# Graph attention: the order of the score add and the V-row weighting on VectorE

### What is the reference?

```python
score = einsum('ehd,ehd->eh', Q[dst], K[src]) / sqrt(HD)
score = score + relu(efeat @ W1 + b1) @ W2 + b2     # the edge network
m = segment_max(score, dst)
ex = exp(score - m[dst])
alpha = ex / segment_sum(ex, dst)[dst]
out = segment_sum(alpha[:, :, None] * V[src], dst)
```

### What was edited?

The score add (with the copy that wraps the score ring once every four chunks) is put ahead of the weighting of the second half of the preceding chunk's V rows. The operations, their shapes and their waits stay the same.

```diff
                     if before and k % 2 == 0:
                         norm_apply(PASS_VALUE, b - 1)
-                    if value:
-                        weigh(c, kc, 1)
                     if full:
                         add_mlp(g, k)
                         if k == RING - 1:
                             wrap_scores(i)
+                    if value:
+                        weigh(c, kc, 1)
                     if not static or g < CHUNKS:
                         make_narrow(g, k % 2)
                         shift_scores(g, k % 2, ...)
```

### Where does the old version spend its time?

One profiled execution on the slowest core, in us unless ns is written; L12 is line 12 of the kernel. 1 busy time (PEld: TensorE's weight loads), 2 busy tenths in 40 slices (PEclk: granted clock), 3 DMA queues, 4 the chain that ended last, 5 costly groups with the idle time before them and its releaser, 6 DMA issues. The chain is left out here.

```text
span 3110.1 us, 64690 instructions
## 1 busy us (share of the span) xinstructions
PE 2393.2 (77%) x17775; PEld 1893.5 (61%) x17775; DVE 1820.7 (59%) x5197; ACT 1196.2 (38%) x2905; POOL 1665.6 (54%) x1779
## 2 busy tenths in 40 slices
PE   8788888888456555657677775667777799999998
PEld 6444444444455555546566664556666488888887
DVE  4588888887655555556766775676777422111222
ACT  3467677666000000025555553555555311111100
POOL 0677666662477777767777774777777300000000
PEclk9899999998587878778888888998999799999999
DMA  7898778773233333334444442443444222222332
GB/s 236 248 265 260 241 238 233 240 235 106 70 109 111 110 110 110 111 87 128 130 130 130 128 129 83 125 122 114 123 123 123 78 95 101 100 100 100 107 121 89
DMA packets 185890, 435.24 MB, mean 140 GB/s; under 512 B 43235, under 2 KB 89689, under 8 KB 185817
## 3 DMA queue, kind: packets, MB, share of 16 engines
q0 software_dynamic: 93184, 272.74, 29.7%
q1 hardware_dynamic: 89034, 158.35, 15.8%
q10 hardware_dynamic: 3600, 3.28, 0.3%
HBM read 390.51 MB, written 43.70 MB: 140 GB/s over the span
## 5 line engine op out<-in xcount | busy, mean ns | idle before, releaser
L834 POOL DMA_INDIRECT gath<-h_table,idx_slot x1248 | 1208.0, 968 | 371.2 <-issue 342.9
L1425 PE MATMUL banks<-onehot,gath 128*128 128x128 f32 x4992 | 799.7, 327 | 549.5 <-DMA gath<-h_table,idx_slot 521.1
L1425 PEld LDWEIGHTS banks<-onehot,gath 128*128 128x128 f32 x4992 | 740.3, 235 | 620.9 <-DMA gath<-h_table,idx_slot 471.9
L1635 PE MATMUL banks<-gath,misc 128*128 128x256 bf16 x1875 | 515.2, 275 | 0.0
L1635 PE MATMUL banks<-acc,misc 128*128 128x256 bf16 x2500 | 417.5, 276 | 8.4 <-DVE gath L2315 3.2
L2165 DVE TENSOR_SCALAR gath<-w_qkv 128x400 bf16<-128x400 f32 x800 | 283.3, 426 | 3.5
L2051 DVE TENSOR_TENSOR acc<-acc,banks 128x256 f32 x156 | 65.7, 421 | 365.2 <-PE banks L1425 354.9
L1635 PEld LDWEIGHTS banks<-acc,misc 128*128 128x128 bf16 x2500 | 243.4, 98 | 48.9 <-DVE gath L2315 13.6
L832 POOL DMA_INDIRECT rh<-kv_table,idx_slot x208 | 215.9, 1038 | 101.7 <-issue 53.7
L832 POOL DMA_INDIRECT gath<-kv_table,idx_slot x208 | 217.1, 1044 | 92.6 <-issue 57.7
L1960 DVE TENSOR_SCALAR onehot<-iota_f,rel,ew_pad 128x128 f32<-128x128 f32 x832 | 225.8, 360 | 33.0 <-DVE x_rows L2143 18.9
(11 more groups left out here) (242 smaller groups left out, 3668.1 us busy)
## 6 DMA issues: line engine op xcount, KB each, us to landing
misc<-counts SPq DMA_DIRECT2D x75, 800.0 KB, 4.3
counts<-misc SPq DMA_DIRECT2D x25, 800.0 KB, 3.8
gath<-h_table,idx_slot POOLq DMA_INDIRECT x1248
rh<-in_dst_rows SPq DMA_DIRECT2D x106, 128.0 KB
w_qkv<-in_ef_t SPq DMA_DIRECT2D x106, 128.0 KB
q_win<-q_table SPq DMA_DIRECT2D x210, 64.0 KB
rh<-mask_dram SPq DMA_DIRECT2D x424, 8.0 KB
kv_table<-onehot SPq DMA_DIRECT2D x25, 256.0 KB, 2.3
```

The lines of the kernel that those rows point to most:

```text
L834: pool.indirect_dma_start(row_slot[:, k, t, :], None, source, row_index).then_inc(gath_done[k][t // HALF], 16)
L1425: last = nc.tensor.matmul(banks[:, 3 * k + c, 0:P], row_slot[:, k, t, c * P:(c + 1) * P], onehot[:, k, t, :], start=(t == 0), stop=(t == T ...
L1635: last = nc.tensor.matmul(banks[:, slot, 0:D], c_slot[:, slot, c, :], parts[n % 2][j][:, c, :], start=(c == 0 and j == 0), stop=(c == NB - ...
```

### What were the times without the change?

| | before |
|---|---|
| time, median of 3 | 3114.14 us |
| profiled execution, its own time | 3111.94 us |
| its span | 3110.1 us |
| busy TensorE matmul (PE) | 2393.2 us (77%) |
| busy VectorE (DVE) | 1820.7 us (59%) |
| busy GpSimd (POOL) | 1665.6 us (54%) |
| busy ScalarE (ACT) | 1196.2 us (38%) |
| mean granted TensorE clock | 0.891 |

### What did the forecast say?

The attention loop's engines wait for each other, so TensorE's wait for the score add in even chunks was taken as on the path. The sum, 21 x 0.35 = 7.4 us less, gave 3107 us, range 3101 to 3112.

### Faster or slower?

The kernel now needs 0.57% less time.

The changed kernel took 3093.68 us (median of 4 runs, 3092.35 to 3094.19) against 3112.66 us for the kernel before beside it (median of 4, 3108.92 to 3114.28): 19.0 us less. The ratio is 0.9943, with a 95% interval of 0.9929 to 0.9956. The forecast was 3107 us, 3101 to 3112.

A forecast was written before the change was run, and what follows sets the result against it.

The forecast's parts named there:

- the sum: 21 x 0.35 = 7.4 us: Attention stage: TensorE's wait for the score add occurs 21 times, even chunks only; 0.35 us saved each, all on the path.
- The path term: Even chunks: score add ends earlier, transposes fill TensorE's idle time, second-half sums start 0.42 us sooner; counted as 0.35 us.
- ScalarE as the next limit: Even chunks: ScalarE idles only 0.37 us before the exponentials, so the 0.42 us gain was counted as 0.35 us.
- the odd chunks give nothing: Odd chunks: transposes follow the network's products without a wait, and those wait for ScalarE, so the swap gains nothing.
- the other side: ScalarE already binds even chunks; in some 31 others weighting's 0.21 us delay reaches the sums: 6.5 us, 3120.6 us; slower: 0.05.

### Why was the prediction right in direction and wrong in size?

**The main cause.** Of the 14.2 us gained in the steady chunks (16 to 51 of the 52), about 9.2 us came from TensorE's clock and 5.0 us from the shorter path of the scores, by the chunk times of one profile each. Before, TensorE waited 1.07 to 1.14 us in each steady even chunk for the score add, and at the end of seven of those waits its granted clock fell to 0.50, the 1.2 GHz level. The chunks with these falls and the ones behind them took 10.7 us more than chunks of their kind. After the change there was one fall, and 1.5 us by the same count. That the wait brings the falls on was shown in both directions. With the old order and idle products filling the wait, the kernel took 3098.09 us instead of 3109.79, with no fall in the steady chunks and no score earlier. With the new order and the wait put back it took 3111.64 us, with eight falls. The medians give a like division: filling the wait alone gained 11.7 us, and the changed kernel lies another 4.4 us lower, at 3093.68.

The Trainium skill, "TensorE: Matmul & The Clock Gate", Part 1, says that the gate sets the clock by how busy the array has been of late, and that it has two states, 1.2 and 2.4 GHz; the trace agrees, with 0.50 behind the wait and 1.00 on either side. The same part puts the penalty of the first ramp, from the lower to the upper state, at under 1% of a typical kernel's span. The falls here are another case, as they recur inside a loop: they cost 10.7 of 3110.1 us, 0.34%, and yet that is more than half of what this change moved.

**The failed step: "the sum: 21 x 0.35 = 7.4 us".** The sum priced the wait as lost time alone, one chunk at a time, and had no term for what the wait does to the matmuls behind it. That term was the larger one, 9.2 us. It was to be seen in the profile before: in seven of the steady even chunks the query products behind the wait took 1.75 to 2.08 us, against 1.13 us otherwise, and the odd chunks that followed took 12.7 to 14.2 us in place of 11.78. The forecast rested on one even chunk and the odd chunk behind it, and both lay between falls. A smaller part of the miss lies in the starting figure: the forecast counted from 3114.14 us, the median of 3 runs, and 20 later runs of the same kernel gave 3109.79.

**The path term was sound for one chunk.** The forecast was 0.35 us per even chunk, with ScalarE as the next limit. Where nothing interfered the even chunks shrank by 0.44 us (13.02 to 12.58). ScalarE did become the limit: its exponential (L939) started with no wait behind its copies, where it had waited 0.37 us. But in seven of the seventeen even chunks between 16 and 51 the gain was only 0.08 us. In these the normalisation ahead of the add took longer, 0.61 to 0.64 us instead of 0.41, which pushed back the add and the weighting. Timeline of the kernel after, one of them (L832 is the gather that GpSimd issues):

```profile
646.23 0.95 POOL L832 DMA_INDIRECT rh<-kv_table,idx_slot  x1 [1.18 <-PE banks L1393]
...
646.67 0.62 DVE L2143 TENSOR_SCALAR x_rows<-ysum,mv,rec 128x256 f32 x1
...
647.52 0.22 DVE L1983 SCALAR_TENSOR_TENSOR rh<-rh,banks 128x64 f32<-128x64 f32 x1 [0.23 <-DVE x_rows L2143]
...
647.89 0.49 PE L1367 MATMUL banks<-ident,rh 128*64 128x128 f32 x3 [0.33 <-DVE rh L1983]
...
648.93 0.64 PE L1390 MATMUL banks<-rh 128*32 128x256 f32 x8 [0.55 <-DVE rh L1998]
```

The same two steps in the kernel before:

```profile
661.71 0.94 POOL L832 DMA_INDIRECT rh<-kv_table,idx_slot  x1 [1.24 <-PE banks L1393]
...
662.11 0.41 DVE L2143 TENSOR_SCALAR x_rows<-ysum,mv,rec 128x256 f32 x1
```

In all seven the normalisation started 0.42 to 0.45 us behind the start of such a gather and ended 1.06 us behind it, however late it had started; in the steady chunks of the kernel before it started at most 0.405 us behind one and took 0.41 us. This points to GpSimd as what holds the normalisation up, but no run moved the gathers alone, so it is not shown.

So 10 x 0.44 + 7 x 0.08 = 5.0 us, the path's share of the 14.2 us; 17 x 0.35 = 6.0 us was the forecast for the same chunks. With the swap in the even chunks alone the normalisation kept its 0.41 us, all seventeen shrank by about 0.43 us, and the path gave 7.4 us (without what stood behind falls, the steady chunks went from 433.8 to 426.4 us). That this equals the forecast's sum, which was for 21 chunks, is chance. That profile had two falls, which took 3.6 us.

**Right: the odd chunks give nothing.** With the swap there alone the kernel took 3108.36 us against 3109.79, ratio 0.9995 (0.9985 to 1.0005).

**Right: the other side did not come about.** The forecast's opposite case was that in the odd chunks the weighting, which now comes behind the 0.21 us add, would hold up the sums and cost 6.5 us. Counted from the start of the network's products (L1332), the weighting there ended 0.68 to 0.89 us in, after 0.34 to 0.45 before, so it came later by more than the add alone. The sums still started 1.45 us in, as before, and these chunks stayed at 11.78 us.

**Not explained by the change.** In the pair of profiles the first chunk came 3.1 us earlier after than before. In the four other profiles its place lay between these two, 1.6 to 2.3 us ahead of the kernel before, with and without the gain; the kernel with the wait put back also had it early and gained nothing. This is taken as spread between executions, which is not shown. Without it the steady chunks' 14.2 us and the 1.9 us of the chunks ahead of them make 16.1 us, which is also the gain against the 20 later runs of the kernel before.

### What carries over to other kernels?

A wait on TensorE can cost more than its length: look at the granted clock and at the duration of the same matmul in the stretch behind it, over many turns of the loop and not in one or two. Shortening the wait paid twice here; and where the data cannot come sooner, spare products that fill the wait can keep the clock up, which here gave 11.7 us with nothing on the path shortened. In a loop whose kinds of turn alternate, find the kind in which the wait occurs: here the change was worth something only there.

### What did the runs show of the hardware?

- The clock fell behind some of the waits of 1.07 to 1.14 us and not behind others of the same length and place: seven of the seventeen steady even chunks before. In the kernel with the wait put back the falls came in two evenly spaced runs (the slow sums at 357.0, 408.1, 459.3 and 510.8 us, and again at 588.0, 639.2, 690.4 and 741.6 us), some 51 us apart, every four chunks. With the swap in odd chunks alone the spacing was the same. In every steady even chunk of the six profiles another TensorE wait, of 1.11 to 1.12 us, stands ahead of the network's last products, which take 1.07 us and are followed by the wait for the scores. Whether a fall needs both waits was not tried, nor what picks the waits that bring one.
- After the change a single fall still came, behind a wait of 0.56 us, and with the swap in the even chunks alone two, behind waits of 0.55 us. The shorter wait made falls rarer and did not end them; with the wait filled there was none in the steady part.
- The same VectorE normalisation of 128x256 took 0.41 us in every even chunk of the kernel before, and 0.61 to 0.64 us in seven of the kernel after, which runs the same instructions in another order. The slow ones all ended 1.06 us behind the start of a GpSimd gather, and so did the one slow normalisation (0.65 us) of the kernel with the wait put back, which had started 0.410 us behind it. Those that started 0.407 us or less, or 0.657 us or more, behind a gather took 0.41 us in all six profiles. Why stays open.
